# Attention with the key chunk innermost in the exponentials' buffer, and a softmax product kept in PSUM

### What is the reference?

```python
S = jnp.einsum('bhnd,bhmd->bhnm', Q, K) / dh ** 0.5
W_tau = jax.nn.softmax(S, axis=-1)
W_sigma = 1.0 / ((1.0 + jnp.abs(S) / b_) ** 2 + t_ ** 2)
W_sigma = W_sigma / W_sigma.sum(axis=-1, keepdims=True)
tau = jnp.einsum('bhnm,bhmd->bhnd', W_tau, V)
sigma = jnp.einsum('bhnm,bhmd->bhnd', W_sigma, V)
f = 0.5 * tau + 0.5 * sigma
```

### Which lines change?

`pw` is stored as [2, 282, 9] instead of [2, 9, 282] in each partition. ScalarE's two exponentials write their rows of 141 with 36 bytes from one element to the next (4 before). VectorE's sum reads the eight summed values of a column side by side (1,128 bytes apart before). TensorE's moving operands from `pw`, 282 columns in the nine output matmuls and 141 in two of the four sum matmuls of a unit, have 36 bytes from column to column (4 before). Besides, the scaled softmax part is written over the output in PSUM and not to `t1` in SBUF, so that the closing add reads one operand from PSUM, and TensorE's next output matmul waits for that add too (`3 * u + 3`).

```diff
@@ -1139,7 +1139,7 @@
         v8 = k.sb(c, "s7_values", [P, 2, NKC, D])
         a = k.sb(c, "s7_abs", [P, 2, NKC, L])
         w = k.sb(c, "s7_ln_cauchy", [P, NKC, L])
-        pw = k.sb(c, "s7_exp_and_cauchy", [P, 2, NKC, 2 * L])
+        pw = k.sb(c, "s7_exp_and_cauchy", [P, 2, 2 * L, NKC])
         zs = k.sb(c, "s7_chunk_sums", [P, 2, 2 * L])
 
         mx = k.sb(c, "s7_max", [P, L], BF16)
@@ -1147,7 +1147,6 @@
         nm = k.sb(c, "s7_neg_max", [HG, L], BF16)
         lz = k.sb(c, "s7_ln_sums", [P, 2 * L])
         rz = k.sb(c, "s7_inv_sums", [P, 2 * L])
-        t1 = k.sb(c, "s7_softmax_part", [P, L])
         t2 = k.sb(c, "s7_cauchy_part", [P, L])
         hsel = k.sb(c, "s7_head_rows", [HG, P], BF16)
         hself = k.sb(c, "s7_head_rows_f32", [HG, P])
@@ -1247,11 +1246,11 @@
                 u, n = 4 * i + p, p % 2
                 if 0 in chunks:
                     pe.wait_ge(vb_ready, 2 * u + 10)
-                    pe.wait_ge(parts, 3 * u + 2)
+                    pe.wait_ge(parts, 3 * u + 3)
                     pe.wait_ge(exp_ready, u + 3)
                     pe.wait_ge(cauchy, u + 2)
                 for j in chunks:
-                    nc.tensor.matmul(o_pw, vb[:, n, j, :], pw[:, n, j, :], start=(j == 0), stop=(j == NKC - 1),
+                    nc.tensor.matmul(o_pw, vb[:, n, j, :], pw[:, n, :, j], start=(j == 0), stop=(j == NKC - 1),
                                      skip_group_check=True)
 
             def turn_maxima(i, p):
@@ -1283,7 +1282,7 @@
                 for dst, cols in ((z_p, slice(0, L)), (z_w, slice(L, 2 * L))):
                     nc.tensor.matmul(dst, hsum[:, 0, :], zs[:, n, cols], start=(dst is z_w), stop=False,
                                      skip_group_check=True)
-                    last = nc.tensor.matmul(dst, hsum[:, 1, :], pw[:, n, NKC - 1, cols], start=False, stop=True,
+                    last = nc.tensor.matmul(dst, hsum[:, 1, :], pw[:, n, cols, NKC - 1], start=False, stop=True,
                                             skip_group_check=True)
                 last.then_inc(sums, 1)
 
@@ -1340,10 +1339,10 @@
                 if new:
                     act.wait_ge(shifted, u + 1)
                     act.wait_ge(sums, u + 1)
-                    nc.scalar.activation(pw[:, n, :, 0:L].rearrange("p (r j) l -> p r j l", r=3),
+                    nc.scalar.activation(pw[:, n, 0:L, :].rearrange("p l (r j) -> p r j l", r=3),
                                          banks(n).rearrange("p r (j l) -> p r j l", j=KB), ACT.Exp).then_inc(exp_ready, 1)
                     act.wait_ge(ln_ready, u + 1)
-                    nc.scalar.activation(pw[:, n, :, L:2 * L], w[:], ACT.Exp, scale=-1.0).then_inc(cauchy, 1)
+                    nc.scalar.activation(pw[:, n, L:2 * L, :].rearrange("p l j -> p j l"), w[:], ACT.Exp, scale=-1.0).then_inc(cauchy, 1)
 
             overlapped_twice(act, NU, 4, step)
 
@@ -1357,7 +1356,7 @@
 
             def chunk_sums(n, cols):
 
-                return nc.vector.tensor_reduce(zs[:, n, cols], pw[:, n, 0:NKC - 1, cols].rearrange("p j l -> p l j"),
+                return nc.vector.tensor_reduce(zs[:, n, cols], pw[:, n, cols, 0:NKC - 1],
                                                AX.X, ALU.add)
 
             def step(new, middle, old):
@@ -1389,11 +1388,12 @@
                     u, n, b = 4 * old[0] + old[1], old[1] % 2, 2 * old[0] + old[1] // 2
                     dve.wait_ge(rz_ready, u + 1)
                     dve.wait_ge(parts, 3 * u + 3)
-                    nc.vector.scalar_tensor_tensor(t1[:], o_pw[:, 0:L], 0.5, rz[:, 0:L], ALU.mult, ALU.mult).then_inc(parts, 1)
+                    nc.vector.scalar_tensor_tensor(o_pw[:, 0:L], o_pw[:, 0:L], 0.5, rz[:, 0:L], ALU.mult,
+                                                   ALU.mult).then_inc(parts, 1)
                     nc.vector.scalar_tensor_tensor(t2[:], o_pw[:, L:2 * L], 0.5, rz[:, L:2 * L], ALU.mult,
                                                    ALU.mult).then_inc(parts, 1)
                     dve.wait_ge(parts, 3 * u + 5)
-                    nc.vector.tensor_tensor(fT[:, n, ds(L * b, L)], t1[:], t2[:], ALU.add).then_inc(parts, 1)
+                    nc.vector.tensor_tensor(fT[:, n, ds(L * b, L)], o_pw[:, 0:L], t2[:], ALU.add).then_inc(parts, 1)
 
             overlapped_twice(dve, NU, 4, step)
```

### Where does the old version spend its time?

How to read it: one execution, slowest core, us unless ns; L and a number is a source line. 1 busy time by engine, 2 the same in 40 slices (tenths; PEclk the granted TensorE clock), 3 DMA queues, 4 the chain that set the end, 5 groups by cost and what they waited for, 6 DMA issues and landing times. The chain is left out here.

```text
span 1278.2 us, 18021 instructions
## 1 busy us (share of the span) xinstructions
PE 992.0 (78%) x5374; PEld 776.6 (61%) x5374; DVE 805.0 (63%) x1651; ACT 558.3 (44%) x862; POOL 519.1 (41%) x416
## 2 busy tenths in 40 slices
PE   6959958981675967999999999740524999999996
PEld 2537745661343645766666766530424999999996
DVE  1656865646896326999999999586873344444431
ACT  1338962214675324655655655200103444555441
POOL 6020005421000114555555554254462666666663
PEclk9959978996997987999999999975556999999998
DMA  9316000000000126242433422001235244445422
GB/s 326 123 21 191 0 1 0 1 0 0 1 0 0 38 61 91 38 74 46 64 63 48 74 42 33 1 0 67 92 125 126 48 104 107 103 107 112 89 24 24
DMA packets 58059, 78.84 MB, mean 62 GB/s; under 512 B 9080, under 2 KB 50529, under 8 KB 55585
## 3 DMA queue, kind: packets, MB, share of 16 engines
q1 hardware_dynamic: 48482, 65.28, 21.3%
q0 software_dynamic: 9536, 13.07, 5.9%
HBM read 56.18 MB, written 22.14 MB: 61 GB/s over the span
## 5 line engine op out<-in xcount | busy, mean ns | idle before, releaser
L1254 PE MATMUL ps<-s_exp_and_cauchy,s_value_blocks 128*128 128x282 f32 x576 | 158.4, 412 | 2.6 <-issue 2.6
L1360 DVE TENSOR_REDUCE s_chunk_sums<-s_exp_and_cauchy 128x141 f32<-128x1128 f32 x64 | 152.4, 2383 | 0.0
L1222 POOL TENSOR_TENSOR s_value_blocks<-s_values,s_head_sum 128x1024 f32<-128x1024 f32 x32 | 75.5, 2360 | 156.8 <-PE ps L1286 151.2
L1893 ACT ACTIVATE s_hidden<-ps 128x360 f32<-128x360 f32 x128 | 60.5, 473 | 138.5 <-PE ps L1754 136.4
L1254 PEld LDWEIGHTS ps<-s_exp_and_cauchy,s_value_blocks 128*128 128x128 f32 x576 | 102.2, 190 | 24.6 <-issue 3.2
L1791 POOL TENSOR_TENSOR s_hidden_low<-s_hidden,s_hidden_high 128x360 fp32r<-128x360 f32 x64 | 83.0, 1300 | 80.1 <-ACT s_hidden_high L1894 79.9
L1754 PE MATMUL ps<-s_w_high,s_hidden_low 128*120 128x256 f32 x384 | 107.8, 281 | 0.0
L1754 PE MATMUL ps<-s_w_low,s_hidden_high 128*120 128x256 f32 x384 | 107.6, 280 | 0.0
L1754 PE MATMUL ps<-s_w_high,s_hidden_high 128*120 128x256 f32 x384 | 107.5, 280 | 0.0
L1754 PE MATMUL ps<-s_xT_high,expert_w_high 128*128 128x360 f32 x256 | 90.5, 353 | 11.4 <-ACT s_hidden_high L1894 10.1
L1242 PE MATMUL ps<-qT,s_key_blocks 128*128 (+1 forms) x576 | 83.0, 301 | 9.8 <-POOL s_key_blocks L1213 9.8
(11 more groups left out here) (289 smaller groups left out, 2380.3 us busy)
## 6 DMA issues: line engine op xcount, KB each, us to landing
s_values<-values SPq DMA_DIRECT2D x128, 128.0 KB, 3.7
expert_w<-in_w_dram SPq DMA_DIRECT2D x16, 1024.0 KB, 7.6
expert_rows<-empty_rows SPq DMA_DIRECT2D x8, 731.2 KB, 10.3
s_rows<-expert_rows SPq DMA_DIRECT2D x8, 731.2 KB
patches<-in_patches_dram SPq DMA_DIRECT2D x2, 1536.0 KB, 12.9
values<-s_v SPq DMA_DIRECT2D x6, 384.0 KB, 2.5
out_dram<-H SPq DMA_DIRECT2D x6, 384.0 KB, 2.9
s_values<-values SPq DMA_DIRECT2D x128, 16.0 KB, 3.8
```

The costliest lines, as they stand in the source:

```text
L1222: nc.gpsimd.tensor_tensor(vb[:, n, 0:NKC - 1, :], v8[:, slot, 0:NKC - 1, cols], same_head, ALU.mult).then_inc(vb_ready, 1)
L1254: nc.tensor.matmul(o_pw, vb[:, n, j, :], pw[:, n, j, :], start=(j == 0), stop=(j == NKC - 1), skip_group_check=True)
L1360: return nc.vector.tensor_reduce(zs[:, n, cols], pw[:, n, 0:NKC - 1, cols].rearrange("p j l -> p l j"), AX.X, ALU.add)
L1893: nc.scalar.activation(hid[:, r % RING, :], ps[:, 2 + r % 2, 0:HC], ACT.Silu)
```

### How fast was the old version?

| what | value |
|---|---|
| median of 3 runs | 1280.52 us (1279.68 to 1280.96) |
| profiled execution, its own time | 1280.01 us |
| its span | 1278.2 us |
| PE busy | 992.0 us (78%) |
| DVE busy | 805.0 us (63%) |
| ACT busy | 558.3 us (44%) |
| POOL busy | 519.1 us (41%) |
| first and last sum over chunks start at | 495.7 and 807.0 us |
| mean granted TensorE clock | 0.896 |

### Faster or slower?

Run time went up by 11.0%.

The kernel after takes 1421.45 us (median of 4 runs, 1420.54 to 1422.8), against 1280.62 us before: a ratio of 1.110 (95% interval 1.108 to 1.112), 141 us more. The forecast was 1256 us. The span of the profiled execution is 1419.2 us.

What follows compares the result with a forecast made beforehand. TensorE was taken to bound the kernel, its 9.35 us a unit unchanged; losing a wait of 0.65 to 0.85 us over 32 units saves 21 to 27 us, giving 1256 us, 8 times in 10 between 1246 and 1405.

Steps and rivals of the forecast that it cites:

- TensorE's own work: Attention body: TensorE's own work of 9.35 us a unit was claimed to stay the same after the change.
- a fetch at half the rate: TensorE's moving columns 36 bytes apart: 4.7 us more a unit, 14 us in all, kernel near 1402 us; slower: 0.39.
- the hidden fetch: TensorE's reads of columns 36 bytes apart fit within about 0.9 ns per fp32 column; likeliest case, 1256 us.
- the penalty of a new line: SBUF accesses crossing to a new 16-byte line pay; VectorE's 2.11 ns agree, no row shows it for TensorE.
- the gain on VectorE: Sum over chunks 2.38 to about 1.3 us, two a unit giving 2.2 us back; closing add 757 to about 307 ns.
- TensorE's wait for the negated maxima: Before the head sums TensorE stands 0.85 us; a wait of 0.65 to 0.85 us a unit was to go.
- The forecast gain: Attention body: TensorE's removed wait of 0.65 to 0.85 us a unit, over 32 units 21 to 27 us.
- ScalarE has room: ScalarE, busy 29.19 us of 50, was claimed to have room for slower writes.
- The later wait of the output matmul: TensorE's output matmul waits later, for the closing add; claimed hidden under the next scores.

### Why was the prediction wrong?

**The main cause.** The matmuls' moving columns lie 36 bytes apart in SBUF, and TensorE takes twice as long for them: a record with 282 columns follows the last after 0.50 us, and followed after 0.24 us when the columns were side by side. A unit of attention (one sequence, half of the features) has 18 such records, 18 x 0.26 = 4.7 us, and two head sum matmuls that read the same buffer, whose record pairs span 0.67 instead of 0.40 us, some 0.5 us in all. Together with the 9.09 us that a unit takes when TensorE never waits and its columns are side by side, that is 14.3 us; 14.36 was measured. TensorE was already the engine with the most work. With only this reading pattern put into the kernel before, it took 1422.43 us (ratio 1.110), as the whole change did (1421.45 us, 1.110). With only this pattern taken out of the kernel after, it took 1254.88 us. The difference of the whole change and that run is 166.6 us (they were measured at different times, when the kernel before took 1280.62 and 1282.29 us); per unit it is 14.36 - 9.09 = 5.27 us, and over 32 units 169 us.

**The step that failed.** The prediction took TensorE's own work as fixed, 9.35 us a unit, on the guess that a fetch of columns far apart hides in the 0.9 ns that TensorE spends on an fp32 column. It does not hide: a column now takes 0.50 us / 282 = 1.8 ns. The profile had a warning in it. VectorE read the same buffer with far steps at 2.11 ns an element, almost twice the 1.17 ns that it took for an element in PSUM, and the 1306 ns / 1,128 = 1.16 ns that neighbours cost it in the kernel after. That slow read was counted as something to gain on VectorE, and the same steps were then handed to TensorE, which could afford them less. The prediction named a fetch at half the rate as its way to the other side, and gave it less weight than the hidden fetch. It put this case at 1402 us, 19 us short, and two terms of that sum are too small. Its 4.7 us more a unit are already used up by the 18 long records (18 x 0.26); the four short ones, 0.5 us as measured, come on top. And 9.35 + 4.7 = 14.05 us a unit, 4.05 more than the 10.0 before, would give 1410 us over the 32 units, not 1402. In the other direction, its 9.35 us were 0.26 too many, as told below.

The Trainium skill (SBUF — State Buffer, Door 1: The DMA port swizzle) says that full bandwidth wants at least two accesses to each 16-byte line, and that going to a new line each time is penalised. The runs agree: with TensorE's columns 8 bytes apart, two to a line, the kernel before took 1283.98 us (ratio 1.002), with 16 bytes, a new line each time, 1416.72 us (ratio 1.106). The same note gives 4 fp32 elements as a step that is free; that is the 16-byte run, which paid in full, so there the measurement decides. The prediction had the penalty of a new line beside it and let the absence of a TensorE row in the profile count against it; by that rule the slow outcome was the likelier one.

**What was right: the gain on VectorE.** The forecast was a sum of about 1.3 us instead of 2.38, an add of about 0.31 us instead of 0.76, and TensorE's wait for the negated maxima gone, to 1256 us, if TensorE's work stayed the same. The sum took 1.31 us and the add 0.305 us, and with TensorE's columns side by side in the kernel after the time was 1254.88 us, with no idle time on TensorE. With only VectorE's reads put side by side in the kernel before it was 1252.76 us, ratio 0.977. In the kernel after, VectorE's work is shorter and buys nothing: the slow matmuls fill the time, and VectorE is busy 23.91 of 50 us.

**What was too small in it.** The forecast gain was 21 to 27 us; these two runs gained 27.4 and 29.5 (the kernel before took 1282.29 us beside them). The forecast took TensorE's 9.35 busy us as its own work, yet without the wait a unit takes 9.09 us in both runs. A record's time runs on beyond the start of the next one (0.40 us long, starts 0.24 us apart), so where a wait follows, a part of the wait shows as busy. In the kernel before, the last four output records ahead of the head sums are

```profile
708.54 1.22 PE L1254 MATMUL ps<-s_exp_and_cauchy,s_value_blocks 128*128 128x282 f32 x4
```

and the head sums start at 710.61, 2.07 us after them, of which the profile calls 0.85 idle. With TensorE's columns side by side in the kernel after, the head sums start 701.18 - 700.12 = 1.06 us after the same four records, which span 1.22 us there too. The wait was worth 1.01 us in that unit. That 1256 us came within 2 us of this run is in part luck, since the kernel before was 1.8 us slower beside it.

**What was right: ScalarE has room.** Its two exponentials write with 36 bytes between elements and went from 1.22 and 1.25 us to 2.47 and 2.51. With TensorE's columns put side by side, ScalarE was busy 45.46 of 50 us, and the kernel was within 2.1 us of the kernel before with VectorE's near reads alone, where ScalarE wrote packed rows. That is a net figure, since the two differ in the PSUM part and by 0.04 us in VectorE's sum as well. The room was nearly used up: 9.09 us a unit against some 8.3 of ScalarE's work.

**What was right: the PSUM part is off the path.** The later wait of the output matmul was expected to be hidden. Put alone into the kernel before, this part gave 1282.8 us, ratio 1.001 (1.000 to 1.002): the add is 0.45 us shorter, and VectorE then waits some 0.45 us longer for the scores.

What stays open is how the 8-byte step comes to cost 0.2%. Its records are 0.25 us apart instead of 0.24, some 0.2 us of work a unit, while the time grew by 3.3 us, 0.1 a unit; about half therefore fell into TensorE's idle time. VectorE's sum took 2.40 us there instead of 2.38, and why it did is not known.

### What carries over to other kernels?

A layout has a reader that gets neighbours and another that gets long steps; give the neighbours to the engine that sets the pace, and price the steps on every writer and reader before the change is made. If one engine's row shows a nearly doubled time per element for a step in SBUF, assume the same factor on the others until a run says otherwise; here it was 1.8 for VectorE, 2.0 for ScalarE and 2.1 for TensorE. Here keeping TensorE's operand packed was worth 167 us, and the near sum 27 to 30 us: a way to get the second without giving up the first (a packed copy for one of the two readers, for instance) was not tried.

### What did the runs show of the hardware?

- TensorE, fp32, 282 moving columns at full granted clock (1.00, the 2.4 GHz level): record starts 0.24 us apart with columns 4 bytes apart, 0.25 with 8, 0.49 with 16 and 0.50 with 36.
- ScalarE's writes to SBUF pay too: 1,269 elements in 1,216 ns with neighbours and in 2,466 ns with 36 bytes between them, reading the same PSUM banks. Its second exponential, which reads SBUF, went from 1,253 to 2,506 ns.
- VectorE's reads of SBUF: 1,128 elements in 2,380 ns at 1,128 bytes apart and in 1,305 ns with eight neighbours and 36 bytes from group to group. From PSUM, at 564 bytes from element to element within a bank, it read 1,269 elements in 1,482 ns, while the absolute values, which read the same elements in their order, took 1,470 ns: long steps in PSUM did not cost it the factor of two.
